# Routing of a mixture of experts in two groups, the first inside the attention before it

## The diff under test

Batches 0 to 10 become group 0 and batches 11 to 15 group 1. The gelu and the logits of group 0 are computed in attention batch 14; ScalarE copies the logits out of PSUM to SBUF. The choice, the counts and the slots of group 0 are computed in batch 15. GpSimd scatters group 0 as soon as its slots are there, with the two last `finish` calls (the power that gives 1/std of batches 14 and 15) set between scatters, and the very last weight rest behind group 0. The output rows are computed from the already masked slots of both choices (256 columns) in place of the unmasked ones (128 columns).

```diff
-GROUPS = ((0, B),)
+EARLY = B - 5
+GROUPS = ((0, EARLY), (EARLY, B - EARLY))
+FINISH_AT = (2, 5)
...
@@ gpsimd
                 rest(b, half, p, 0)
                 if where not in (0, 1):
                     finish(b - 2)
-                rest(b, half, p, 1)
+                if where != B - 1:
+                    rest(b, half, p, 1)
...
-            finish(B - 2)
-            finish(B - 1)
+
             def scatter(g, b0, nb):
                 pool.wait_ge(r_slot, g + 1)
                 for b in range(b0, b0 + nb):
+                    if b in FINISH_AT:
+                        finish(B - 2 + FINISH_AT.index(b))
                     pool.wait_ge(r_x, b + 1)
...
             pool.wait_ge(r_zero, 17)
-            for g, (b0, nb) in enumerate(GROUPS):
-                scatter(g, b0, nb)
+            scatter(0, *GROUPS[0])
+            rest(B - 1, HB - 1, 1, 1)
+            scatter(1, *GROUPS[1])
...
@@ tensor
+            def logits(dst, c0, lo, hi):
+                for b in range(lo, hi):
+                    last = mm(dst[:, c0 + b * E:c0 + (b + 1) * E], XT[:, 0, b * P:(b + 1) * P], rw2[:], start=True, stop=True)
+                return last
...
                 if not first:
                     oT_(b - 1, second, where >= 3)
+                if last:
+                    prefix(0, *GROUPS[0])
                 pv2(b, 0, p, first)
                 if not last:
                     k_proj(b + 1)
+                if where == B - 2:
+                    pe.wait_ge(r_gelu, 1)
+                    pe.wait_ge(r_hev, b - 2)
+                    logits(bank[5], D + P, 0, EARLY).then_inc(r_lg, 1)
                 t2(b, 2, False)
...
-            logits(0)
             pe.wait_ge(x_r, B)
             x2_turn(B - 1).then_inc(r_x2T, 1)
-            logits(1)
+            pe.wait_ge(r_gelu, 2)
+            logits(bank[4], 0, EARLY, B - 1)
             pe.wait_ge(r_hev, B - 1)
             hidden(B - 1)
-            logits(2)
-            logits(NG - 1).then_inc(r_lg, 1)
-            prefix(0, 0, B)
+            pe.wait_ge(r_gelu, 3)
+            logits(bank[4], 0, B - 1, B).then_inc(r_lg, 1)
+            prefix(1, *GROUPS[1])
+            totals()
...
@@ scalar
+            def gelu(lo, hi):
+                act.wait_ge(r_hev, hi)
+                A(XT[:, 0, lo * P:hi * P], XT[:, 0, lo * P:hi * P], ACT.Gelu).then_inc(r_gelu, 1)
+
+            def logits_out():
+                act.wait_ge(r_lg, 1)
+                A(lgs, bank[5][:, D + P:D + P + EARLY * E], ACT.Copy).then_inc(r_lgev, 1)
+
             def batch(b, half, p, where):
                 first, last = where == 0, where == B - 1
                 if not first:
                     tev2(b - 1, 3, False)
+                if where == B - 2:
+                    gelu(0, EARLY)
                 e2(b, 0, first)
...
                 tev2(b, 2, False)
+                if where == B - 2:
+                    logits_out()
                 e2(b, 3, False)
...
             x2_norm(B - 2)
             keep_x2(B - 2)
-            for g in range(NG - 1):
-                gelu(g)
             x2T_out(B - 2, False)
             hidden_out(B - 2)
+            gelu(EARLY, B - 1)
             x2_norm(B - 1)
             keep_x2(B - 1)
             x2T_out(B - 1, True)
             hidden_out(B - 1)
-            gelu(NG - 1)
-            act.wait_ge(r_sub, 1)
+            gelu(B - 1, B)
+            act.wait_ge(r_sub, 2)
...
@@ vector, in the attention's batch
                 if not first:
                     p_rest(b - 1, 3)
+                if last:
+                    choose(0, *GROUPS[0])
                 if where >= 2:
                     residual2(b - 2, where >= 3)
...
                 if not last:
                     k_rest(b + 1, 1 - p)
+                if last:
+                    slots(0, *GROUPS[0])
                 p_rest(b, 2)
...
@@ vector, behind the attention
-            for g, (b0, nb) in enumerate(GROUPS):
-                choose(g, b0, nb)
+            choose(1, *GROUPS[1])
+            slots(1, *GROUPS[1])
             block_table()
```

More of the change, by code:

```diff
@@ L186, in build @@
         after, coef = rt[:, 9 * P:9 * P + BLOCKS * E], rt[:, 9 * P + BLOCKS * E:9 * P + 2 * BLOCKS * E]
+        lgs = rt[:, 9 * P:9 * P + EARLY * E]
         t_ex, t_row = rt[:, 12 * P:12 * P + BLOCKS], rt[:, 12 * P + BLOCKS:12 * P + 2 * BLOCKS]
@@ L244, in build @@
         HB = B // 2
-        (r_x, r_x2T, r_x2Tev, r_hev, r_hT, r_gelu, r_lg, r_r, r_sub, r_exp, r_first, r_second, r_pos, r_cr, r_slot, r_meta, r_zero,
+        (r_x, r_x2T, r_x2Tev, r_hev, r_hT, r_gelu, r_lg, r_r, r_sub, r_exp, r_lgev, r_first, r_second, r_pos, r_cr, r_slot, r_meta, r_zero,
          r_scat, r_ca, r_caT, r_caTev, r_ld, r_b2) = [sem("r_" + n) for n in (
-            "x", "x2T", "x2Tev", "hev", "hT", "gelu", "lg", "r", "sub", "exp", "first_choice", "second_choice", "positions", "cr",
+            "x", "x2T", "x2Tev", "hev", "hT", "gelu", "lg", "r", "sub", "exp", "logits_out", "first_choice", "second_choice", "positions", "cr",
             "slots", "meta", "zero", "scat", "ca", "caT", "caTev", "ld", "b2")]
@@ L611, in v_proj @@
                     pe.wait_ge(x_vev, b)
+                if routed == B - 2:
+                    pe.wait_ge(r_lgev, 1)
                 if routed:
@@ L698, in wo_, with prefix, totals @@
                 last.then_inc(x_wo, 1)
+            def logits(dst, c0, lo, hi):
+                for b in range(lo, hi):
+                    last = mm(dst[:, c0 + b * E:c0 + (b + 1) * E], XT[:, 0, b * P:(b + 1) * P], rw2[:], start=True, stop=True)
+                return last
+            def prefix(g, b0, nb):
+                end = b0 + nb
+                cols = slice(b0 * E, end * E)
+                to = bank[(4, 6)[g]]
+                pe.wait_ge(r_cr, 8)
+                if g == 0:
+                    pe.wait_ge(x_klo, B)
+                mm(to[:, cols].rearrange("p (b e) -> p b e", b=nb), onesb[:], basec[:].unsqueeze(1).broadcast_to([P, nb, E]),
+                   start=True, stop=False, skip_group_check=True)
+                for k in range(TOP):
+                    M = Mb[:, k * P:(k + 1) * P]
+                    if k == 0:
+                        pe.wait_ge(r_first, g + 1)
+                    else:
+                        pe.wait_ge(r_second, g + 1)
+                    for b in range(end - 1):
+                        lo = max(b0, b + 1)
+                        mm(to[:, lo * E:end * E].rearrange("p (b e) -> p b e", b=end - lo), onesb[:],
+                           M[:, b * E:(b + 1) * E].unsqueeze(1).broadcast_to([P, end - lo, E]), start=False, stop=False,
+                           skip_group_check=True)
+                    last = mm(to[:, cols], trib[:], M[:, cols], start=False, stop=(k == TOP - 1), skip_group_check=True)
+                last.then_inc(r_pos, 1)
+            def totals():
+                mm(bank[5][:, 0:TOP * P], onesb[:], Mb, start=True, stop=True).then_inc(r_pos, 1)
             def batch(b, p, where):
@@ L725, in batch @@
                 if not last:
-                    v_proj(b + 1, False, where >= 3)
+                    v_proj(b + 1, False, where if where >= 3 else 0)
                 if not first:
@@ L740, in _ @@
                 batch(2 * i + 1, 1, 3)
-            batch(B - 2, 0, 3)
+            batch(B - 2, 0, B - 2)
             batch(B - 1, 1, B - 1)
@@ L1064, in _ @@
                 batch(2 * i + 1, i, 1, 3)
-            batch(B - 2, HB - 1, 0, 3)
+            batch(B - 2, HB - 1, 0, B - 2)
             batch(B - 1, HB - 1, 1, B - 1)
@@ L1068, in _ @@
             hidden_out(B - 3)
-            def gelu(g):
-                act.wait_ge(r_hev, NG * (g + 1))
-                A(XT[:, 0, g * 512:(g + 1) * 512], XT[:, 0, g * 512:(g + 1) * 512], ACT.Gelu).then_inc(r_gelu, 1)
             x2_norm(B - 2)
             keep_x2(B - 2)
-            for g in range(NG - 1):
-                gelu(g)
             x2T_out(B - 2, False)
             hidden_out(B - 2)
+            gelu(EARLY, B - 1)
             x2_norm(B - 1)
@@ L1325, in x2_shift, with ch, choose @@
                                        op1=ALU.mult).then_inc(x_nmr, 1)
+            step = [0]
+            def ch(ins):
+                step[0] += 1
+                ins.then_inc(r_r, 1)
+                dve.wait_ge(r_r, step[0])
+            def choose(g, b0, nb):
+                cols, bs = slice(b0 * E, (b0 + nb) * E), slice(b0, b0 + nb)
+                e3 = lambda t: t[:, cols].rearrange("p (b e) -> p b e", b=nb)
+                be = lambda t: t[:, bs].unsqueeze(2).broadcast_to([P, nb, E])
+                lg = lgs.rearrange("p (b e) -> p b e", b=nb) if g == 0 else e3(bank[4])
+                first, second = e3(Mb), Mb[:, P + b0 * E:P + (b0 + nb) * E].rearrange("p (b e) -> p b e", b=nb)
+                dve.wait_ge(r_lgev if g == 0 else r_lg, 1 if g == 0 else 2)
+                dve.wait_ge(r_cr, 8)
+                for top, src, M in ((t_mx, lg, first), (t_mx2, e3(t_l2), second)):
```

(44 more changed lines are left out.)

## What the kernel has to compute

```python
x = layernorm(x + attn(x, ...))
x = layernorm(x + xattn(x, ctx_512, Wq, Wkv_expand, Wout))
x = layernorm(x + ffn(x, rw1, rw2, w1, b1, w2, b2))

def ffn(x, rw1, rw2, w1, b1, w2, b2):
    logits = gelu(x @ rw1) @ rw2                 # 256 -> 128 -> 8
    probs = softmax(logits)
    wgt, idx = top_k(probs, 2)
    out = 0
    for e in range(8):
        Ye = gelu(x @ w1[e] + b1[e]) @ w2[e] + b2[e]      # 256 -> 1024 -> 256
        Ce = gelu(b1[e]) @ w2[e] + b2[e]
        for k in range(2):
            mask = idx[..., k] == e
            active = any(mask)
            out = out + active * wgt[..., k:k+1] * where(mask[..., None], Ye, Ce)
    return out
```

## Where the time went without the edit

| what | value |
|---|---|
| time, median of 3 runs | 668.26 us (667.61 to 668.75) |
| the profiled execution's own time | 671.13 us |
| its span | 669.3 us |
| mean granted TensorE clock | 0.86 |
| PE busy | 513.6 us (77%) |
| DVE busy | 349.2 us (52%) |
| ACT busy | 278.3 us (42%) |
| POOL busy | 174.9 us (26%) |
| one weight rest on GpSimd (`rest`), 32 of them | mean 2.13 us |
| one scatter on GpSimd, 32 of them | mean 0.97 us busy |

### Profiler output for the unedited kernel

The page is one execution under the profiler, slowest core; times in us unless marked ns, Lnnn a source line. Parts: engine busy times, 40 slices in busy tenths (PEclk is TensorE's granted clock), DMA queues, the critical chain, the costliest instruction groups (busy, mean ns, idle before and its releaser), DMA issues. The chain is left out here.

```text
span 669.3 us, 15199 instructions
## 1 busy us (share of the span) xinstructions
PE 513.6 (77%) x5103; PEld 407.3 (61%) x5104; DVE 349.2 (52%) x754; ACT 278.3 (42%) x671; POOL 174.9 (26%) x170
## 2 busy tenths in 40 slices
PE   4676879999999999865003899999999998994530
PEld 4644646667667676654003688888888887773210
DVE  0254746878788787844600343435353542432864
ACT  0011357787888878761001333242424233331022
POOL 2810103344353443521771000000000000002773
PEclk9985677999999999975555799999999999998555
DMA  8200899923222232200222011110111011111353
GB/s 280 72 1 0 282 340 381 380 92 105 91 97 97 65 110 84 95 1 17 102 102 79 17 33 49 60 50 29 49 47 63 17 48 41 31 31 56 97 153 106
DMA packets 52722, 64.42 MB, mean 96 GB/s; under 512 B 3920, under 2 KB 48112, under 8 KB 52432
## 3 DMA queue, kind: packets, MB, share of 16 engines
q1 hardware_dynamic: 30064, 33.68, 15.5%
q10 hardware_dynamic: 19504, 21.76, 9.5%
q0 software_dynamic: 3120, 8.52, 4.1%
HBM read 32.75 MB, written 31.20 MB: 96 GB/s over the span
## 5 line engine op out<-in xcount | busy, mean ns | idle before, releaser
L1100 ACT ACTIVATE work<-bank,b1s 128x256 f32<-128x256 f32 (+1 forms) x192 | 73.6, 436 | 151.3 <-PE bank L823 151.1
L1517 DVE TENSOR_TENSOR stage<-bank,stage 128x512 f16<-128x512 f32 (+1 forms) x24 | 14.5, 602 | 159.8 <-ACT stage L1108 159.8
L418 POOL TENSOR_TENSOR w_hi_bf_lo_f<-stage,w_hi_bf_lo_f 128x1024 f32 (+1 forms) x32 | 68.2, 2131 | 98.1 <-ACT w_hi_bf_lo_f L1021 98.1
L819 PE MATMUL bank<-stage,w_hi_bf_lo_f 128*128 128x256 bf16 (+1 forms) x384 | 87.9, 263 | 6.4 <-DVE stage L1517 4.9
L820 PE MATMUL bank<-stage,w_hi_bf_lo_f 128*128 128x256 f16 (+1 forms) x384 | 87.3, 260 | 0.0
L839 PE MATMUL bank<-w_hi_bf_lo_f,XT 128*128 x320 | 87.3, 273 | 0.1
L840 PE MATMUL bank<-w_hi_bf_lo_f,XT 128*128 x320 | 87.3, 273 | 0.0
L841 PE MATMUL bank<-w_hi_bf_lo_f,XT 128*128 x320 | 87.2, 273 | 0.0
L823 PE MATMUL bank<-stage,w_hi_bf_lo_f 128*128 128x256 bf16 (+1 forms) x384 | 72.5, 262 | 0.1
L454 POOL DMA_INDIRECT XT<-y_by_block,zidx x1 | 1.0, 980 | 258.4 <-issue 258.4
L1256 DVE TENSOR_REDUCE rmax<-bank 128x4 f32<-128x512 f32 x64 | 42.4, 684 | 25.0 <-PE bank L635 24.9
(11 more groups left out here) (270 smaller groups left out, 1167.1 us busy)
## 6 DMA issues: line engine op xcount, KB each, us to landing
x_by_slot<-zrow ACTq DMA_DIRECT2D x1, 19200.0 KB, 65.8
stage<-in_w SPq DMA_DIRECT2D x32, 512.0 KB, 3.4
stage<-x_by_slot SPq DMA_DIRECT2D x16, 256.0 KB, 2.7
y_by_block<-work SPq DMA_DIRECT2D x16, 256.0 KB, 2.2
XT<-in_xT ACTq DMA_DIRECT2D x2, 1024.0 KB, 6.5
X<-in_x SPq DMA_DIRECT2D x1, 2048.0 KB, 11.8
out_x<-X SPq DMA_DIRECT2D x16, 128.0 KB, 1.8
stage<-x_by_slot SPq DMA_DIRECT2D x8, 128.0 KB, 2.0
```

The costliest lines, as they stand in the source:

```text
L418: pool.tensor_tensor(out=lo, in0=raw, in1=hi, op=ALU.subtract).then_inc(x_conv, 1)
L819: mm(dst, wt, e_xT[p][:, c * SW:c * SW + w], start=(c == 0), stop=False)
L1100: last = A(e_h[:, m * SW:m * SW + w], bank[m // 2][:, (m % 2) * SW:(m % 2) * SW + w], ACT.Gelu, bias=b1s[:, bass.ds(e * IC + m, 1)])
```

## A guess before measuring

GpSimd's queue of 32 scatters was taken to set the end: a first issue 18.4 us earlier, less 4 us inside the queue, gave net 14.4 us. It predicted 654 us, with 647.5 to 661 us holding it 8 times in 10.

## Measured

Run time went down by 1.2%.

The changed kernel takes 661.23 us, the median of 5 executions, against 668.26 us before. That is 7.0 us, half of the 14.3 us that were forecast, and at the upper end of the forecast's range. The quotient of the two medians is 0.9895; the ratio by the executions that are not slow is 0.9879, with a 95% interval from 0.9846 to 0.9911. Timed again beside the kernel before in two later sets of executions, it took 663.25 us against 669.79 us (a ratio of 0.992, 0.9881 to 0.996) and 667.75 us against 669.75 us (0.9955, 0.9909 to 1.0001), so in the last set the gain is not clear of the noise. Its executions fall into two lots: 16 of 24 took 660.5 to 667.7 us with a mean granted clock of 0.858 to 0.873, and 8, called the long ones here, took 670.0 to 672.6 us with 0.844 to 0.847. The kernel before took 666.6 to 673.7 us in the same sets.

A forecast was written before the change was run, and what follows sets the result against it.

The forecast's parts named there:

- GpSimd's queue sets the end, and an earlier start is gained in full: 32 scatters ahead of the expert stage: whatever starts this queue earlier is gained in full, until the tables bind.
- 4 for the weight rest, the two finishes and the waiting: Inside GpSimd's scatter queue: weight rest of 2.1 us, two finishes of 0.55 us and a little waiting, 4 us together.
- The slots of batches 0 to 10 are known at about 295 us, the first issue comes at 296 us: Start of GpSimd's queue after the early routing: first issue at 296 instead of 314.4 us, 18.4 us earlier.
- three terms, 8.0 us together: What delays the slots in the last attention batches: gelu 3.7 us, choice 3.2 us, slot sums 1.1 us.
- The clock, named as a way to end slower, 4 us: Last two attention batches: added waits let the clock fall, another 4 us; part of the slower case, 673 us, slower 0.04.
- the forecast's own 28.1 us: From VectorE's first maximum of batch 14 to the slots: the 20.1 us of before plus the forecast's terms.
- The gelu costs 3.7 us: ScalarE in batch 14: two table loads of 1.28 us and about 1.5 us of gelu; about 3.7 us delays the exponentials.
- The choice costs 3.2 us: VectorE's early choice in batch 15: 12 operations of at most 0.29 us with no gap there, 3.2 us.
- The slot sums cost 1.1 us: The slot sums ahead of the first scatter push the queue's start back by 1.1 us.
- The tables bind only later: Routing tables behind the attention: the last copy starts near 340 us, the first expert transpose near 346 us.
- The way in which it could have ended slower, scatters that take twice as long beside a busy VectorE: First dozen scatters take twice as long, 15 us; with the clock's 4 us this gives 673 us; slower 0.04.
- the queue's gain: Early scatters on GpSimd: 14.4 us net and 8 us of early routing cost make 22.4 us.

## Review

### Why the time fell by half of the forecast

The main cause of the outcome: the kernel got faster because GpSimd's queue of 32 scatters, which sets the start of the expert stage, begins earlier (its first scatter at 302.3 us and not 314.4 us), and it gained only 7.0 us instead of 14.3 us because the early routing lengthens the last two attention batches by 17 us where 8 were forecast: from VectorE's first maximum of batch 14 to the slots of batches 0 to 10 it takes 37.4 us, and 20.1 us over the same stretches before. Most of the excess stands in the second half of batch 14, 12.84 us against 6.30 us before, where TensorE runs eleven narrow logits products that no term had counted and then works at half its clock. With all of the early routing left in but the scatters in their old place, the kernel took 684.3 us against 669.8 us before and 663.3 us for the changed kernel beside it: the early routing costs 14.6 us and the early scatters bring 21 us.

Point by point:

- *GpSimd's queue sets the end, and an earlier start is gained in full.* Right. The queue took 43.2 us from first to last issue (302.33 to 345.50 us), by the forecast 39.5 and 4 for the weight rest, the two finishes and the waiting. The first expert transpose came 6.2 us after the start of the last issue, 6.1 us before (the forecast's 5.1 us counts from the issue's end), and the expert stage was as long as before, 309.0 against 309.3 us.
- *The slots of batches 0 to 10 are known at about 295 us, the first issue comes at 296 us.* Wrong, and this is the step that failed: the sum of what pushes the start back had no term for TensorE and none for its clock. The first issue came at 302.3 us in the execution closest to the median, and at 310.6 and 311.8 us in two of the long ones (670.0 and 670.8 us). The first of these three had even reached batch 14 2.8 us earlier than the profile before (264.03 against 266.82 us; its clock had been 0.97 against 0.90 between 100 and 150 us). From the first maximum of batch 14 to the slots it took 37.4 us, where 20.1 us and three terms, 8.0 us together, had been counted.
- *The missing term: the early logits on TensorE.* The forecast counted ScalarE's gelu and VectorE's choice, and nothing for the engine that is busiest in the attention. TensorE waits 1.19 us for the hidden values of batch 11 and then runs 22 passes of 8 columns, 2.59 us at the full clock and up to 4.83 us at half of it. With one product of 88 columns in their place, the second half of batch 14 took 11.83 us and not 16.82 us, in two profiles in which the clock had fallen ahead of it alike. At the full clock their cost is an estimate: that half took 6.30 us before, and 7.72 us with one product of 0.43 us and the clock held; 7.72 less 0.43 and plus 2.59 is 9.9 us, so they come to about 3.6 us with their wait.
- *The clock, named as a way to end slower, 4 us, and left out of the sum.* It fell in every profile of the changed kernel. Before, the granted clock stayed at 1.00 through both batches, until 292 us. The early gelu with its two table loads leaves TensorE idle for 4.6 us, and behind it the clock falls to 0.50, 1.2 GHz, in the first half of batch 14; in two long executions it stayed there for over 30 us (from 273 to 308 us in one of them), in the execution near the median it was back after 3 to 4 us and fell again at 281 us, right behind the narrow logits passes. The Trainium skill says of the clock (TensorE: Matmul & The Clock Gate, Part 1) that "the default state is throttled, and activity releases the throttle"; the traces agree, with the fall to 0.50 behind 4.6 us of idle time at an engine that had been granted 1.00 for over 100 us.
- *What the clock cost.* By the estimate of 9.9 us above, the second half of batch 14 lost 2.9 us to it in the execution near the median (12.84 less 9.9) and 6.9 us in a long one (16.82 less 9.9); its first half was 1.1 and 1.7 us longer than the 9.67 us that it takes with the clock held. With 18 more mask products on TensorE to fill the idle time, and nothing else changed, the time from the first maximum of batch 14 to the slots stayed at 37.4 us, since the clock then fell in the logits. One wide product in place of the narrow passes, alone, left 36.6 us, since the clock fell with the idle time. With both edits the clock held through both batches and the same stretch took 30.9 us. So the forecast's own 28.1 us (20.1 us and 8.0 us of terms) was 2.8 us too small even then; that the first scatter came at 296.4 us, where the forecast had it, is in part luck, as this execution had reached batch 14 2.2 us earlier than the profile before (264.62 against 266.82 us). It is one profile, of an execution of 655.9 us; the kernel's other four executions took 660.1 to 661.1 us, against 671.65 us for the kernel before beside it, and what they lost is not shown. It leaves out the logits of ten batches, so it is no better kernel.
- *The gelu costs 3.7 us.* Nearly right, 0.4 us too small: with the clock held, the first half of batch 14 is 4.1 us longer than before (9.67 against 5.54 us). The single gelu over 1408 columns took 1.38 us where 1.5 had been taken.
- *The choice costs 3.2 us.* Too small: batch 15 grew by 4.7 us in its first half, and by 4.4 us where the clock was held. VectorE's and GpSimd's timelines after show one operation of the twelve that took 2.06 us instead of 0.25:

```profile
291.61 0.25 DVE L1372 TENSOR_TENSOR XT<-XT 128x88 bf16<-128x88 f32 x1
291.90 2.06 DVE L1376 SCALAR_TENSOR_TENSOR XT<-XT 128x88 f32<-128x88 bf16 x1
293.99 0.25 DVE L1368 TENSOR_REDUCE XT<-XT 128x11 f32<-128x88 f32 x1
```
```profile
291.68 2.16 POOL L421 TENSOR_TENSOR w_hi_bf_lo_f<-stage,w_hi_bf_lo_f 128x1024 f16<-128x1024 f32 x1 [4.79 <-ACT w_hi_bf_lo_f L1037]
```

  It began 0.2 us after GpSimd's weight rest and ended 0.1 us behind it. In the other runs the rest fell elsewhere in the choice, and the long operation moved with it. In the profile with the idle time filled by products, the rest began within 0.01 us of the third operation. That one and the fourth, which has one input, took their usual time; the fifth, which has two, took 1.78 us and ended 0.1 us behind the rest:

```profile
292.38 0.24 DVE L1374 TENSOR_REDUCE XT<-XT 128x11 f32<-128x88 f32 x1
292.66 1.78 DVE L1375 TENSOR_TENSOR XT<-XT 128x88 bf16<-128x88 f32 x1
```
```profile
292.09 2.24 POOL L421 TENSOR_TENSOR w_hi_bf_lo_f<-stage,w_hi_bf_lo_f 128x1024 f16<-128x1024 f32 x1 [4.10 <-ACT w_hi_bf_lo_f L1040]
```

  With the scatters in their old place, the third operation took 2.23 us beside a rest that began with it at 295.70 us. The Trainium skill (SBUF — State Buffer, "SBUF: two separate sides") has VectorE and GpSimd share one pair of ports that a VectorE operation with two inputs in SBUF takes for itself against a GpSimd operation that reads SBUF, and whichever starts first blocks the other to its end. The traces agree: the operation that waited has two inputs in SBUF, began with the rest or behind it, and lasted to the rest's end, while the one with a single input ran beside the rest. No run left the rest out of batch 15.
- *The slot sums cost 1.1 us.* Nearly right: the stretch from the last maximum to the slots grew by 0.8 us (3.84 against 3.01 us).
- *The tables bind only later.* Right. Their last copy started at 347.85 us, not near 340 us, and still ended 3.3 us before the first expert transpose, where 27.6 us had lain between the two before. No run shows how far the scatters could move ahead before the tables bind.
- *The way in which it could have ended slower, scatters that take twice as long beside a busy VectorE.* It did not happen: each of them took 0.96 to 1.04 us from the second on, but for one of 1.14 us, and nearly all followed each other 1.27 us apart where no finish and no weight rest stood between them. The other half of that sentence, the clock in the last two batches, did happen: by the estimates above about 4 us in the execution near the median, as it had been priced, and about 9 us in a long one.

In sum, for the execution near the median: of the 9.3 us by which these stretches outgrew the forecast, about 3.6 us are the logits on TensorE and 4.1 us the half clock in batch 14, both by the estimate above, 1.5 us the choice, most of it the one stalled operation, and 0.4 us the gelu, less 0.3 us at the slot sums. With the 2.8 us that this execution had gained ahead of batch 14 and 0.3 us in the queue, the last scatter came 8.4 us earlier and not 14.4 us.

What stays open: how long a fall of the clock lasts in one execution and in another; whether the narrow logits passes or the 1.2 us of waiting ahead of them bring the second fall. For the passes speaks one pair of profiles with the idle time filled: the clock fell with the narrow passes and held with the one wide product, each behind a wait of 1.2 us. Against them speaks the profile with a copy in place of the early gelu, in which it fell within 0.4 us of the first pass. Open is also why the long executions had already lost 3.7 us ahead of batch 14, and what the four executions without a profile lost.

### What to carry to other kernels

When work is moved into a loop to free a queue behind it, count it on every engine of the loop, above all on the one that is busiest: the queue's gain of 21 us was forecast well (22.4 us), and a few narrow products on TensorE that nobody had counted took part of it back. A stall of some microseconds in a loop that runs at the full clock costs more than its own length when TensorE idles through it, since what follows may run at half the clock; look for the rows after the stall, not only for the stall. An execution's time that comes in two lots is a hint to look at the granted clock, stretch by stretch, before any difference of a few microseconds is explained.

### What the runs showed of the hardware that had not been expected

- Products of 128x8 in float32 kept TensorE busy by the profile (22 passes in 3.94 us, 2.00 us busy of 2.00 in the window from 278 to 280 us), and the granted clock fell from 1.00 to 0.50 during them, behind a wait of 1.18 us; in the profile with one product of 88 columns in their place, behind a wait of 1.19 us, it stayed at 1.00. It is one profile of each.
- Indirect scatters from GpSimd were not slowed by a busy attention: 0.96 us each and 1.27 us apart in it and behind it.
- One VectorE operation of 88 columns with both inputs in SBUF took 2.06 us beside a GpSimd operation, eight times its usual 0.25 us, in each profile of the changed kernel. In the runs in which GpSimd's operation began elsewhere in the choice, another operation with two such inputs took 1.78 to 2.23 us, and one with a single input, 0.24 us, was not held up.
